# Two row gathers in flight instead of one, with a semaphore for each half of the samples

## The chip, the cores and the metric

The kernel runs on the eight cores of one Trainium2 chip. Each core takes an eighth of the batch (512 samples) and works alone, without talking to the others. The metric is the time of the whole launch on the device, in microseconds (us), which is that of the slowest core.

The engines of a core are called here by their names: TensorE (PE in the rows, PEld for its weight loads), VectorE (DVE), ScalarE (ACT), GpSimd (POOL) and SyncE (SP). They run side by side and meet only at semaphores.

## What is computed

The reference is an attentional factorization machine. For each sample, 40 indices pick 40 rows of 64 numbers (`V_table`) and 40 linear weights (`lin_table`):

```
linear_part = sum(lin_table[x], axis=1)
embd = V_table[x]                                  # batch x 40 x 64
pw = embd[:, :, None, :] * embd[:, None, :, :]     # all pairs of fields
h = relu(einsum('bijk,ka->bija', pw, W1) + b1)
scores = einsum('bija,ao->bijo', h, W2) + b2
probs = softmax(scores, axis=2)
weighted_embd = sum(sum(probs * pw, axis=2), axis=1)
out = sigmoid(linear_part + weighted_embd @ Wf + bf)
```

The batch is 4096, the type float32.

## The kernel before

**Samples.** A core's 512 samples are two groups (g = 0, 1) of two halves (h = 0, 1) of 128. A half fills the 128 partitions of a gathered row tile.

**Gathers.** One gather is an indirect DMA of 128 rows: for one field and one half it brings the 64 embedding values and the linear weight. A group needs 40 x 2 = 80 gathers, numbered r = 0..79, field r // 2, half r % 2; even r read the table `lin_first`, odd r `lin_last`, so the two are told apart in the rows. All 160 are issued by GpSimd in one queue, in order (line 257). Eight gathers make a block of four fields (m = 0..9), and each block of each group has one semaphore, `rows_there[g][m]`, which stands at 16 x 8 once all eight have landed.

**What GpSimd waits for.** Two things hold a gather back. In group 0, gathers 4 to 55 each wait until the gather just before has landed (`SINGLY`, lines 251 to 253): one in flight. Gathers 0 to 3 and 56 to 79 of group 0 and all of group 1 have no such wait. Besides, by the table `ASKED_AT`, each half block (4 gathers) waits until the steps ahead of a given one have been through their first matmul: in group 0 from gather 32 on (gathers 32, 36, 40, ... at steps 1, 3, 4, 6, 8, 10, 12, 14, 17, 19, 22, 24), and in group 1 gather 4e at step 26 + 2e, two gathers a step.

**Steps.** A group has 52 steps, numbered on through both groups (0 to 103). Most are a pair of blocks ("cross"), the rest pairs within blocks ("near", "far"). A cross step is a product on VectorE (line 445), 16 matmuls with W1 on TensorE (line 323, function `hidden`), two Relu calls on ScalarE (line 407), and 8 matmuls with W2 (line 338, `scores`), which TensorE does one step later. Four product buffers and two pairs of PSUM banks let VectorE run up to three steps ahead.

**Turns.** Before a block can be used, TensorE turns it (four transposes, line 275, `turn_fields`) and ScalarE copies it out (line 372). TensorE's program has each turn at a fixed place: behind `hidden` of a given step and ahead of `scores` of the step before it. For group 0 blocks 0 and 1 are turned ahead of all, blocks 2 to 9 at steps 1, 3, 7, 10, 15, 20, 29 and 37; for group 1 at steps 47, 48, 50, 52, 56, 60, ... 76. TensorE stands at a turn until the block's eight gathers have landed, and everything behind it stands too.

**The rest.** From step 78 on TensorE also computes Gram matrices of the samples (line 309) and turns their results (line 295). After the last step come the softmax and the sums of the last group, mostly on VectorE, and the output.

Of the kernel before, what the change touches and what calls it, by code (L numbers as in the profile page):

```python
# [27 lines left out]
HALVES = 2  # L28
FPC = BANK // P
# [5 lines left out]
HRING = 4  # L35
ZRING = 2
GRAM_ROWS = 12
SINGLY = (4, 56)


def steps_of(blocks):
# [21 lines left out]

def attentional_fm(nc, x_idx, lin_first, lin_last, W1, b1, W2, b2, Wf, bf, sorting, out):
    G, _, FH = x_idx.shape
    F = FH // HALVES
    K = W1.shape[0]
    ROW = K + 1
    BLOCKS = F // FPC
# [8 lines left out]
    with ExitStack() as ctx:  # L78
# [3 lines left out]
        def sem(name):  # L82
            return ctx.enter_context(nc.semaphore(name))
# [40 lines left out]
        slot_zero = sem("slot_zero")  # L124
        slot_ready = sem("slot_ready")
        idx_loaded = [sem(f"idx_loaded{g}") for g in range(G)]
        rows_there = [[sem(f"rows{g}_{m}") for m in range(BLOCKS)] for g in range(G)]
        turned = sem("turned")
        emptied_act = sem("emptied_act")
        emptied_dve = sem("emptied_dve")  # L130
# [31 lines left out]
        def units_before(step):  # L162

            return len([1 for g, k, _ in UNITS if g * NS + k < step])
# [33 lines left out]
        def turn_bank(n):  # L198
            return TURN_BANKS[n % 2]
# [19 lines left out]
        @block.sync  # L219
        def _(sp):  # L220
            def twice(t, columns):

                return bass.AP(tensor=t.tensor, offset=0, ap=[[0, HALVES], [columns, K], [1, columns]])

            sp.dma_start(idx[:, 0, :], x_idx[0]).then_inc(idx_loaded[0], 16)
            sp.dma_start(w1[:], twice(W1, K)).then_inc(w_loaded, 16)
            sp.dma_start(b1_col[:], twice(b1, 1)).then_inc(w_loaded, 16)
            sp.dma_start(w2_col[:], twice(W2, 1)).then_inc(w_loaded, 16)

            sp.wait_ge(rows_there[0][2], 16 * FPC * HALVES)  # L230
            for g in range(1, G):
                sp.dma_start(idx[:, g, :], x_idx[g]).then_inc(idx_loaded[g], 16)
            sp.dma_start(sorter[:], sorting).then_inc(more_loaded, 16)
            sp.dma_start(b2_col[:], b2.rearrange("(a o) -> a o", o=1).to_broadcast([P, 1])).then_inc(more_loaded, 16)
            sp.dma_start(wf_col[:], twice(Wf, 1)).then_inc(more_loaded, 16)
            sp.dma_start(bf_col[:], bf.rearrange("(a o) -> a o", o=1).to_broadcast([P, 1])).then_inc(more_loaded, 16)

            sp.wait_ge(y_ready, 1)
            sp.dma_start(out.rearrange("(c p) -> c p", p=P), y_rows[:]).then_inc(stored, 16)
            sp.wait_ge(stored, 16)  # L240

        @block.gpsimd
        def _(pool):
            nc.gpsimd.memset(ident[:], 0.0).then_inc(id_zero, 1)
            pool.wait_ge(id_zero, 1)
            nc.gpsimd.affine_select(out=ident[:], in_=ident[:], compare_op=ALU.not_equal, fill=1.0, base=0,
                                    pattern=[[-1, P]], channel_multiplier=1).then_inc(id_ready, 1)
            for g in range(G):
                pool.wait_ge(idx_loaded[g], 16)
                for r in range(FH):  # L250
                    if g == 0 and SINGLY[0] <= r < SINGLY[1]:

                        pool.wait_ge(rows_there[g][(r - 1) // (FPC * HALVES)], 16 * ((r - 1) % (FPC * HALVES) + 1))
                    if (g, r) in ASKED_AT:

                        pool.wait_ge(z_done, units_before(ASKED_AT[g, r]))
                    nc.gpsimd.indirect_dma_start(  # L257
                        out=raw[:, g, r // HALVES, ROW * (r % HALVES):ROW * (r % HALVES + 1)], out_offset=None,
                        in_=(lin_first, lin_last)[r % HALVES],
                        in_offset=bass.IndirectOffsetOnAxis(ap=idx[:, g, r:r + 1], axis=0)).then_inc(  # L260
                            rows_there[g][r // (FPC * HALVES)], 16)

        @block.tensor
        def _(pe):
            def bank_free(n):

                if n >= 2:
                    pe.wait_ge(emptied_act if by_act(ORDER[n - 2]) else emptied_dve, emptied_count(n - 2))

            def turn_fields(n):  # L270
                _, g, m = ORDER[n]
                bank_free(n)
                pe.wait_ge(rows_there[g][m], 16 * FPC * HALVES)
                for j in range(FPC):
                    mm = nc.tensor.transpose(ps[:, turn_bank(n), P * j:P * (j + 1)], raw[:, g, FPC * m + j, 1:1 + HALVES * K],  # L275
                                             ident[:])
                mm.then_inc(turned, 1)

            def turn_scores(n):
                _, g, b = ORDER[n]  # L280
                bank_free(n)
                pe.wait_ge(more_loaded, 16 * N_MORE)
                pe.wait_ge(scores_staged, g * NB + b + 1)
                for j in range(FPC):
                    mm = nc.tensor.matmul(ps[:, turn_bank(n), j:BANK:FPC], stage[:, P * j:P * (j + 1)], sorter[:], start=True,  # L285
                                          stop=True)
                mm.then_inc(turned, 1)
# [56 lines left out]
            for n in turns_at(-1, ("et",)):  # L344
                turn_fields(n)
            pe.wait_ge(w_loaded, 16 * N_WEIGHTS)
            pe.wait_ge(slot_ready, HALVES)
            for s in range(G * NS):
                hidden(*divmod(s, NS))
                for n in turns_at(s, ("block",)):  # L350
                    turn_scores(n)
                for n in turns_at(s, ("et",)):
                    turn_fields(n)
                parts = turns_at(s, ("gram",))
                if parts:
                    gram_part(*parts)
                for n in turns_at(s, ("dot",)):
                    turn_dots(n)
                if s > 0:
                    scores(*divmod(s - 1, NS))  # L360
# [68 lines left out]
        def _(dve):  # L429
# [28 lines left out]

            def linear_part(g):
                for m in range(BLOCKS):  # L460
                    dve.wait_ge(rows_there[g][m], 16 * FPC * HALVES)
                nc.vector.tensor_reduce(linear[:, HALVES * g:HALVES * (g + 1)],
                                        raw[:, g, :, 0:HALVES * ROW:HALVES * ROW - 1].rearrange("p f h -> p h f"), AX_X,
                                        ALU.add).then_inc(lin_done, 1)
# [111 lines left out]
            for s in range(LAST + 1):  # L576
                product(s)
                if s == FIRST[BLOCKS - 1] + 2:
                    linear_part(0)
                if s == NEXT_AT[BLOCKS - 1] + 2:  # L580
                    linear_part(1)
                for n in turns_at(s - AHEAD, ("block",)):
                    keep_scores(n)
                for n in turns_at(s - AHEAD, ("gram",)):
                    if not by_act(ORDER[n]):
                        keep_gram(n)
                for n in turns_at(s - AHEAD, ("dot",)):
                    keep_dots(n)
                n = s - GRAM_AT - 1
                if 0 <= n < len(GRAM_PARTS):  # L590
                    scale_part(n)
                if s == NS + 8:
                    soft_start(0, 0)
                if s == NS + 10:
                    soft_start(0, 1)
                if s == NS + 17:
                    soft_total(0, 0)
                if s == NS + 19:
                    soft_total(0, 1)
# [25 lines left out]
def build_program(shapes):  # L625
    nc = bass.Bass("TRN2", target_bir_lowering=False)
    args = [nc.dram_tensor(n, shape, dt, kind="ExternalInput").ap() for n, (shape, dt) in shapes.items()]
    groups = shapes["x_idx"][0][0]
    args.append(nc.dram_tensor("y", (groups * HALVES * P,), F32, kind="ExternalOutput").ap())
    attentional_fm(nc, *args)  # L630
    return nc
# [20 lines left out]
```

## Time and profile before

| | us |
|---|---|
| three runs, median (lowest to highest) | 558.53 (558.14 to 558.67) |
| the profiled execution, its own time | 558.29 |
| span of its slowest core (core 1) | 556.7 |
| shortest span (core 4) | 548.3 |
| core 1: TensorE busy with matmuls | 401.2 |
| core 1: VectorE busy | 315.5 |
| core 1: ScalarE busy | 252.2 |
| core 1: GpSimd busy | 218.5 |

The profiled execution's own time is 1.6 us above the span of its slowest core, the time around the program's first and last instruction. Spans and busy times come from the profile of that one execution. A core's granted clock is the share of the full TensorE clock (2.4 GHz) that it was allowed: 1.00 is 2.4 GHz, 0.50 is 1.2 GHz, and a stretch may also be granted 0.81.

### The profile page before, as it was taken

How to read it: one execution, taken by the hardware profiler on the slowest of the kernel's cores; microseconds unless marked ns; L12 is line 12 of the kernel's file. 1: busy time of each engine (PE TensorE's matmuls, PEld its weight loads, DVE VectorE, ACT ScalarE, POOL GpSimd, SP SyncE). 2: the span in 40 equal slices, each digit the busy share in tenths (PEclk: the TensorE clock that was granted, in tenths of full speed). 3: DMA queues.
4: the chain of work that ended last, by engine and by line, in shares of the span. 5: the costliest groups of instructions: out<-in, count | busy, mean ns of one | idle time of the engine just before them, and what ended most of it. 6: DMA issues, size and time to landing. Idle time of an engine off the chain costs nothing.

```text
span 556.7 us, 9667 instructions; the slowest of 8 cores (548.3 to 556.7 us)
## 1 busy us (share of the span) xinstructions
PE 401.2 (72%) x3721; PEld 130.5 (23%) x3721; DVE 315.5 (57%) x309; ACT 252.2 (45%) x257; POOL 218.5 (39%) x166
## 2 busy tenths in 40 slices
PE   0003251556274799999999899999999979999800
PEld 0001010111021222222222232223236635344200
DVE  0003030515063576667665365999988876777696
ACT  0101221242334366575664464787765535555612
POOL 4323333323233888888888357884000000000000
PEclk9999757595778788888888788999999989999965
DMA  1000010000000000100111001000000000000000
GB/s 17 10 12 10 10 18 10 11 12 8 13 11 10 18 18 19 21 18 19 22 19 24 14 16 20 14 17 11 1 2 4 4 2 4 1 1 1 1 1 0
DMA packets 6411, 6.13 MB, mean 11 GB/s; under 512 B 3676, under 2 KB 3808, under 8 KB 6368
## 3 DMA queue, kind: packets, MB, share of 16 engines
q0 software_dynamic: 5120, 5.34, 5.2%
q8 instruction: 32, 0.52, 0.4%
q1 hardware_dynamic: 1248, 0.19, 0.2%
q14 instruction: 11, 0.09, 0.1%
HBM read 5.51 MB, written 0.00 MB: 10 GB/s over the span
## 4 chain that ended last, share of the span: by engine, by line
PE 57%; DMA 25%; issue 9%; DVE 6%; another core or an unknown queue 1%; ACT 1%; POOL 1%; POOLq 0%; DVEq 0%; ACTq 0%
PE ps L323 32%; PE ps L338 16%; DMA raw<-lin_last,idx 13%; DMA raw<-lin_first,idx 12%; PE ps L309 4%; PE ps L295 2%; PE ps L275 1%; PE ps L285 1%; DVE dot L553 1%; ACT hid L407 1%; DVE summed L555 1%; DVE mx L538 1%; DVE total L546 1%; POOL raw L257 1%
## 5 line engine op out<-in xcount | busy, mean ns | idle before, releaser
L445 DVE TENSOR_TENSOR prod<-et 128x2048 f32<-128x2048 f32 x90 | 203.7, 2288 | 188.8 <-ACT et L372 148.4
L407 ACT ACTIVATE hid<-ps,b_col 128x1024 f32<-128x1024 f32 x206 | 221.8, 1117 | 146.7 <-PE ps L323 137.1
L323 PE MATMUL ps<-prod,w 64*64 64x512 f32 x1648 | 227.3, 671 | 10.8 <-DVE prod L445 7.4
L257 POOL DMA_INDIRECT raw<-lin_first,idx x80 | 118.3, 1479 | 89.7 <-DMA raw<-lin_last,idx 59.5
L257 POOL DMA_INDIRECT raw<-lin_last,idx x80 | 99.4, 1243 | 73.4 <-DMA raw<-lin_first,idx 55.6
L338 PE MATMUL ps<-hid,w_slot 128*32 128x512 f32 x824 | 127.2, 674 | 0.7 <-ACT hid L407 0.4
L323 PEld LDWEIGHTS ps<-prod,w 64*64 64x64 f32 x1648 | 57.9, 144 | 177.9 <-issue 176.8
L275 PE MATMUL ps<-ident,raw 128*128 128x128 f32 x80 | 16.9, 348 | 113.3 <-DMA raw<-lin_last,idx 113.3
L372 ACT COPY et<-ps 128x512 f32<-128x512 f32 x20 | 11.7, 583 | 93.5 <-PE ps L275 89.2
L275 PEld LDWEIGHTS ps<-ident,raw 128*128 128x128 f32 x80 | 10.9, 172 | 130.2 <-issue 130.2
L338 PEld LDWEIGHTS ps<-hid,w_slot 128*32 128x32 f32 x824 | 17.3, 112 | 65.8 <-issue 63.5
L309 PEld LDWEIGHTS ps<-scaled,et 64*40 64x40 f32 x1024 | 25.6, 192 | 8.3 <-issue 8.3
L309 PE MATMUL ps<-scaled,et 64*40 64x40 f32 x1024 | 25.1, 258 | 2.9 <-DVE table L520 2.9
L365 PE MATMUL ps<-ident,prob 128*4 128x128 f32 x1 | 0.4, 371 | 24.8 <-ACT prob L426 24.8
L473 DVE TENSOR_SCALAR scaled<-et,wf_col 128x960 f32<-128x960 f32 (+1 forms) x11 | 14.2, 1287 | 2.4 <-ACT et L372 2.4
L481 DVE COPY raw<-ps 104x480 f32<-104x480 f32 (+1 forms) x11 | 7.1, 642 | 13.1 <-PE ps L309 13.1
L393 ACT ACTIVATE table<-table 128x800 f32<-128x800 f32 (+2 forms) x8 | 6.7, 866 | 17.1 <-DVE table L541 17.1
L450 DVE TENSOR_TENSOR prod<-et 128x1024 f32<-128x1024 f32 x10 | 12.2, 1220 | 3.5 <-PE ps L323 3.5
L488 DVE COPY dot<-ps 128x320 f32<-128x320 f32 x20 | 9.4, 492 | 8.3 <-PE ps L295 8.3
L372 ACT ACT_TABLE_LOAD x1 | 1.3, 1283 | 23.8 <-PE ps L275 23.8
L295 PEld LDWEIGHTS ps<-ident,raw 104*128 104x128 f32 x80 | 9.7, 205 | 8.1 <-issue 8.1
L380 ACT COPY raw<-ps 104x480 f32<-104x480 f32 (+1 forms) x11 | 6.0, 546 | 12.1 <-PE ps L309 12.0
(36 smaller groups left out, 122.7 us busy)
## 6 DMA issues: line engine op xcount, KB each, us to landing
raw<-lin_first,idx POOLq DMA_INDIRECT x80, 2.4
raw<-lin_last,idx POOLq DMA_INDIRECT x80, 2.4
idx<-x_idx SPq DMA_DIRECT2D x2, 40.0 KB, 1.8
sorter<-sorting SPq DMA_DIRECT2D x1, 64.0 KB
w<-W SPq DMA_DIRECT2D x1, 32.0 KB
b_col<-b SPq DMA_DIRECT2D x2, 0.5 KB
w_col<-W SPq DMA_DIRECT2D x1, 0.5 KB
wf_col<-Wf SPq DMA_DIRECT2D x1, 0.5 KB
```

The lines of the kernel that those rows point to most:

```text
L257: nc.gpsimd.indirect_dma_start(out=raw[:, g, r // HALVES, ROW * (r % HALVES):ROW * (r % HALVES + 1)], out_offset=None, in_=(lin_first, lin ...
L275: mm = nc.tensor.transpose(ps[:, turn_bank(n), P * j:P * (j + 1)], raw[:, g, FPC * m + j, 1:1 + HALVES * K], ident[:])
L295: mm = nc.tensor.transpose(ps[:, turn_bank(n), P * j:P * j + GP], gram[h][0:GP, FPC * q + j:P * F:F], ident[0:GP, 0:GP])
L309: mm = nc.tensor.matmul(ps[GSTEP * g:GSTEP * g + F, turn_bank((first, second)[h]), F * r:F * (r + 1)], et[half, g, b + r:F * P:P], scaled[ ...
L323: mm = nc.tensor.matmul(ps[K * xy:K * (xy + 1), 2 * (u % ZRING) + h, :], w1[half, :], prod[half, (g * NS + k) % RING, q, :], start=True, s ...
L338: mm = nc.tensor.matmul(ps[32 * c:32 * c + 32, SCORE_BANKS[number % 2], :], w2_slot[:, 32 * t:32 * t + 32], hid[:, u % HRING, BANK * h:BAN ...
L372: nc.scalar.copy(et[:, g, BANK * m:BANK * (m + 1)], ps[:, turn_bank(n), :]).then_inc(emptied_act, 1)
L407: nc.scalar.activation(hid[:, u % HRING, :], z, ACT.Relu, bias=b1_col[:, 0:1]).then_inc(hid_ready, 1)
L445: ins = nc.vector.tensor_tensor(to.rearrange("p q (i x) -> p q i x", i=FPC), one.unsqueeze(1).to_broadcast([P, CHUNKS, FPC, P]), other.uns ...
L450: nc.vector.tensor_tensor(to[:, 0:2], both, both, ALU.mult)
L473: nc.vector.tensor_scalar(scaled[:, n % 2, :, 0:rows, :], et[:].rearrange("p g (f b) -> p g b f", b=P)[:, :, b:b + rows, :], wf_col[:, 0:1 ...
L488: nc.vector.tensor_copy(dot[:, :, h, FPC * q:FPC * (q + 1), :], src).then_inc(emptied_dve, 1)
```

## The change

In place of the one-in-flight wait of gathers 4 to 55 of group 0, every gather from r = 2 on, in both groups, waits until gather r - 2 has landed. Two gathers can then be under way. To tell which of the two has landed, each block has a semaphore for each half: the even and the odd gathers count up separately. Who needs a whole block (SyncE, `turn_fields`, `linear_part`) waits for both. `ASKED_AT` and all other orders stay.

```
-SINGLY = (4, 56)
+IN_FLIGHT = 2
...
-        rows_there = [[sem(f"rows{g}_{m}") for m in range(BLOCKS)] for g in range(G)]
+        rows_there = [[[sem(f"rows{g}_{m}_{h}") for h in range(HALVES)] for m in range(BLOCKS)] for g in range(G)]
...
-            sp.wait_ge(rows_there[0][2], 16 * FPC * HALVES)
+            for h in range(HALVES):
+                sp.wait_ge(rows_there[0][2][h], 16 * FPC)
...
-                    if g == 0 and SINGLY[0] <= r < SINGLY[1]:
-
-                        pool.wait_ge(rows_there[g][(r - 1) // (FPC * HALVES)], 16 * ((r - 1) % (FPC * HALVES) + 1))
+                    if r >= IN_FLIGHT:
+
+                        e = r - IN_FLIGHT
+                        pool.wait_ge(rows_there[g][e // (FPC * HALVES)][e % HALVES], 16 * (e // HALVES % FPC + 1))
...
-                            rows_there[g][r // (FPC * HALVES)], 16)
+                            rows_there[g][r // (FPC * HALVES)][r % HALVES], 16)
...
-                pe.wait_ge(rows_there[g][m], 16 * FPC * HALVES)
+                for h in range(HALVES):
+                    pe.wait_ge(rows_there[g][m][h], 16 * FPC)
...
-                    dve.wait_ge(rows_there[g][m], 16 * FPC * HALVES)
+                    for h in range(HALVES):
+                        dve.wait_ge(rows_there[g][m][h], 16 * FPC)
```

## Rows read from the trace of the kernel before

**Rows 1.** Spans and mean granted clock of three of the eight cores.
```profile
core 1: 556.7 us, clock 0.849
core 2: 556.5 us, clock 0.872
...
core 7: 550.2 us, clock 0.849
```

**Rows 2.** Waits of core 1: who waited for what, total us, times, longest.
```profile
PE ps L275 <- DMA raw<-lin_last,idx: 113.3, 7, 24.5
...
POOL raw L257 <- DMA raw<-lin_last,idx: 59.5, 26, 3.0
```

**Rows 3.** Chain that ended last, core 1, first 12 us: start, length, what.
```profile
7.54 2.39 DMA raw<-lin_last,idx
...
9.97 0.72 issue
```

**Rows 4.** Timeline of core 1, GpSimd: start, length, instruction, idle before and releaser.
```profile
5.11 0.94 POOL L257 DMA_INDIRECT raw<-lin_last,idx  x1 [0.27 <-issue]
...
163.25 2.15 POOL L257 DMA_INDIRECT raw<-lin_first,idx  x1 [2.25 <-DMA raw<-lin_last,idx]
167.61 2.21 POOL L257 DMA_INDIRECT raw<-lin_last,idx  x1 [2.20 <-DMA raw<-lin_first,idx]
```

**Rows 5.** Timeline of core 7, TensorE: the turns of blocks 1 to 6 of group 0.
```profile
48.05 1.09 PE L275 MATMUL ps<-ident,raw 128*128 128x128 f32 x4 [24.27 <-DMA raw<-lin_last,idx]
...
73.86 1.08 PE L275 MATMUL ps<-ident,raw 128*128 128x128 f32 x4 [15.42 <-DMA raw<-lin_last,idx]
...
101.45 1.09 PE L275 MATMUL ps<-ident,raw 128*128 128x128 f32 x4 [16.21 <-DMA raw<-lin_last,idx]
...
128.35 1.09 PE L275 MATMUL ps<-ident,raw 128*128 128x128 f32 x4 [9.89 <-DMA raw<-lin_last,idx]
...
155.80 1.08 PE L275 MATMUL ps<-ident,raw 128*128 128x128 f32 x4 [13.11 <-DMA raw<-lin_last,idx]
...
183.90 1.09 PE L275 MATMUL ps<-ident,raw 128*128 128x128 f32 x4 [10.47 <-DMA raw<-lin_last,idx]
```

**Rows 6.** Timeline of core 7, GpSimd: the last gather of block 6.
```profile
181.36 0.94 POOL L257 DMA_INDIRECT raw<-lin_last,idx  x1 [2.14 <-DMA raw<-lin_first,idx]
```

**Rows 7.** Windows of core 7: PE, PEld, DVE, ACT, POOL busy; clock; DMA share, GB/s.
```profile
188.00:192.00 4.00, 4.00 (x36) 0.91 (x28) 4.00 (x3) 2.92 (x4) 3.46 (x3) 0.92 0.08 14
...
196.00:350.00 154.00, 154.00 (x1060) 38.07 (x1056) 105.07 (x92) 95.70 (x95) 123.28 (x85) 0.81 0.10 19
...
358.00:440.00 82.00, 82.00 (x1232) 34.44 (x1224) 70.44 (x65) 57.34 (x61) 11.62 (x8) 1.00 0.03 6
```

**Rows 8.** Timeline of core 1 in steady steps at granted clock 0.81.
```profile
288.05 2.29 DVE L445 TENSOR_TENSOR prod<-et 128x2048 f32<-128x2048 f32 x1 [1.17 <-PE ps L323]
...
289.18 1.98 POOL L257 DMA_INDIRECT raw<-lin_first,idx  x1 [0.27 <-issue]
...
291.51 2.29 DVE L445 TENSOR_TENSOR prod<-et 128x2048 f32<-128x2048 f32 x1 [1.17 <-PE ps L323]
```

**Rows 9.** Timeline of core 2 in steady steps at granted clock 1.00.
```profile
268.48 2.57 POOL L257 DMA_INDIRECT raw<-lin_last,idx  x1 [0.30 <-issue]
```

**Rows 10.** Windows of core 2, gathers alone: GpSimd busy (count), clock, DMA share, GB/s.
```profile
202.00:274.00 72.00, 62.17 (x33) 1.00 0.09 17
284.00:322.00 38.00, 29.16 (x30) 0.64 0.14 26
```

**Rows 11.** Windows of core 2, all engines, columns as in rows 7.
```profile
284.00:330.00 46.00, 26.18 (x128) 6.90 (x120) 9.16 (x16) 11.55 (x13) 29.46 (x31) 0.63 0.12 22
```

**Rows 12.** Timeline of core 1 where ScalarE waits on what no row explains.
```profile
308.19 0.94 POOL L257 DMA_INDIRECT raw<-lin_last,idx  x1 [0.27 <-issue]
...
311.59 2.12 ACT L407 ACTIVATE hid<-ps,b_col 128x1024 f32<-128x1024 f32 x2 [4.60 <-remote]
```

**Rows 13.** Windows of core 7, gathers alone, columns as in rows 10.
```profile
196.00:298.00 102.00, 86.84 (x57) 0.81 0.10 20
```

## The prediction

> **What bounds the kernel now.** Start with the list of cores: spans of 550.2 to 556.7 us, so whatever counts happens alike on each [rows 1]. Next the chain that ended last: in its first third it is gathers and little else, after that TensorE. The list of waits says the same from TensorE's side: seven turns waited 113.3 us in all for rows, and GpSimd waited again and again for a landing (26 times on odd gathers alone) [rows 2]. So there are two stages. Up to the turn of block 6 of group 0 (at 183.90 on core 7 [rows 5]) one-at-a-time gathers set the pace; from there on TensorE works without a pause worth the name (154.00 of 154 us busy, then 82.00 of 82 [rows 7]). The change acts on the first stage, and it can give back only as much as TensorE's own work there allows.
>
> **The pace of gathers, before.** A gather lands 2.39 us after its start, and GpSimd starts the next 0.02 + 0.72 us behind that [rows 3]: 3.15 us from start to start. Of this 0.94 is the instruction; so the next start is 0.94 + 2.21. A gather that lasts longer passes it on: 2.15 + 2.21 = 4.36, and 163.25 + 4.36 = 167.61, as the rows have it [rows 4]. Two gathers without a wait between them lie 0.94 + 0.27 = 1.21 apart [rows 4, 8].
>
> **The pace after.** Gather r starts at the later of start(r-2) + 3.15 and start(r-1) + 1.21. Since 2 x 1.21 = 2.42 is under 3.15, the first decides: two gathers each 3.15 us, 1.575 each. Could two under way land later than one? Core 2 issued 30 in 38 us, 1.27 each, at a DMA share of 0.14 [rows 10], so the DMA engines are far from full, and I take the landing as unchanged. The bounds are 1.27 (what GpSimd alone can do) and 3.15 (nothing gained); 1.575 follows from the rule and both its terms are rows. The doubled semaphores cost nothing on the path: each waiting engine gets one more wait instruction, in the shade of the last landing.
>
> **When the blocks arrive.** Gather 1 starts at 5.11 [rows 4]; odd gather r then starts at 5.11 + 3.15 x (r-1)/2, and its block is turned 183.90 - 181.36 = 2.54 later [rows 5, 6]. Last gathers 15, 23, 31, 39, 47, 55 give blocks 1 to 6 at 29.7, 42.3, 54.9, 67.5, 80.1 and 92.7 us. In dense steps a gather that meets a VectorE product stretches (below), which may add a few us to the last two.
>
> **When TensorE gets through them.** Here the trace of before can be used again as it stands: between two turns TensorE does the same work as after. That work ran from a turn to the start of the idle time ahead of the next one [rows 5]: block 1: 73.86 - 15.42 - 48.05 = 10.4; block 2: 101.45 - 16.21 - 73.86 = 11.4; block 3: 128.35 - 9.89 - 101.45 = 17.0; block 4: 155.80 - 13.11 - 128.35 = 14.3; block 5: 183.90 - 10.47 - 155.80 = 17.6. Each block's turn is now at the later of its arrival and the end of the work before: 29.7; then 40.1 against 42.3, so 42.3; 53.7 against 54.9, so 54.9; 71.9 against 67.5, so 71.9; 86.2 against 80.1, so 86.2; 103.8 against 92.7, so 103.8. From block 4 on TensorE is the bound and faster gathers would bring nothing. The turn of block 6 moves from 183.9 to 103.8: **80.1 us less**. The last row itself comes 183.9 - 92.7 = 91 us sooner; the 11 us between are rows that lie ready.
>
> **The later rows of group 0.** Gathers 56 to 79 had no wait of their own and now have one, and `ASKED_AT` holds them too. Gather 56 could start at 92 by pace and needs step 11 through its first matmul, which TensorE reaches at about 93: the two meet. The last rows of block 7 are asked for at step 14 (about 100 us), need 4 x 1.575 + 2.5 = 9 us, and are turned at step 20, some 17 us later. Nothing is exposed: 8 us to spare.
>
> **The clock.** Core 7 was granted 0.92 on average between 188 and 192 us, when it had just become dense, 0.81 from 196 to 350 and 1.00 from 358 on, though just as busy: a stretch of some 160 us at 0.81 [rows 7]. After the change TensorE is dense from about 75 us, so I expect the same stretch to begin there, 27 us of it ahead of block 6's turn. Behind that turn 27 us less run at 0.81, which is 27 x 0.19 = 5.1 us. Against it stands that my segments for blocks 4 and 5 were measured at 0.50 to 1.00 and not at 0.81; the slow first steps in them and the missing fast ones cancel to within 3 us.
>
> The Trainium skill (TensorE: Matmul & The Clock Gate, in the part on what is actually happening) says that a peak-current limit takes a die to 13/16 of the clock once three of its cores run dense matmuls, "and holds it while the load lasts". The 13/16 is the 0.81 of the rows; that it holds while the load lasts they contradict [rows 7]. What it would give is rival 3.
>
> **Sum.** Core 7: 550.2 - 80.1 - 5.1 = 465.0. The slowest core, core 1, was 6.5 us behind it [rows 1]; in the part where gathers ran without any limit, ScalarE stood 4.60 us for a matmul result that came late [rows 12], and of that kind is its whole lag (rival 2). A limit of two removes the dense run of gathers it needs, so I count no lag. With 1.6 us around the span: **466.6, say 467 us**. The profiled execution (558.29) lay 0.2 us below the median of the runs, which is no correction worth making; about 0.2% is what a measurement of this kernel can tell from no change.
>
> **GpSimd in dense steps.** A gather that starts while a product runs ends 0.8 us after the product does: 288.05 + 2.29 = 290.34, the gather ends at 291.17 [rows 8]. At granted 0.81 a step lasts 3.46 and fits two gathers (57 in 102 us, 1.79 each [rows 13]), what `ASKED_AT` wants. With the new wait a stretched gather allows the next but one only after 1.98 + 2.21 = 4.19, against 3.46 for two gathers; because the other of the pair is short (3.15) the pair still fits, with less than 0.3 us to spare. At 1.00 a step lasts 2.9 and the gather 2.57 [rows 9]; there 33 went in 72 us, or 1.4 per step [rows 10].
>
> The Trainium skill (GPSIMD Engine Reference, Key points) puts this as a shared SBUF interface that contends with VectorE instructions "in a 2-port perf mode or with two SBUF inputs"; the product has two SBUF inputs, and the trace agrees with 1.98 and 2.57 in place of 0.94. It speaks against the change in so far as faster gathers only run into products sooner; its outcome is rival 1.
>
> **The rivals.**
>
> *1. GpSimd becomes the bound.* When the clock goes back to 1.00, now at step 48 or so, 36 gathers of group 1 are left for the 28 steps up to the last turn. At 1.4 per step 39 fit. If the new wait makes it one per step, 8 are short, and TensorE stands 8 x 1.6 = 13 us, at the turns of blocks 7 to 9: 480 us. For it: the thin margin of the pair. Against: a standing TensorE leaves VectorE idle, and then gathers are short again. 10%.
>
> *2. Late semaphores.* On core 2, from 284 to 322 us, 30 gathers went one each 1.27 us, and TensorE was busy for only 26.18 of 46 us at a granted 0.63 [rows 10, 11], with waits whose releaser had long been done; core 1 had a short run of the same [rows 12]. At 1.79 per gather nothing of it shows (core 7, TensorE 154.00 of 154 [rows 7, 13]). The new 1.575 lies between, nearer to the clean one, and each start hangs on a landing, so that it can't run away. If it still happens, at the change of groups or in the first 70 us, it costs between core 1's 6.5 and core 2's 46 - 26.18 = 20 us: 474 to 487. 14%.
>
> *3. The clock stays at 0.81 to the end.* Of the 465 us some 200 behind the stretch would then be at 0.81: 200 x (1/0.8125 - 1) = 46 us, 513. Against it: 82 us at 1.00 under full load [rows 7]. 6%.
>
> *4. Nothing gained.* Two in flight land one behind the other, 3.15 us per gather: 558. Against: rows 10. 2%.
>
> *5. Slower.* Late semaphores take hold as soon as gathers go at 1.575. In its bad stretch core 2 lost 20 of 46 us. It becomes slower than before only if more than 92 us are lost, 36% of the 160 x 1.575 = 252 us in which gathers run; at core 2's rate, 43%, it would be 108, so 575. It would have to start at this pace in every stretch. 2%.
>
> **How the numbers follow.** My forecast, 66%: 467, its own range 457 (a TensorE without the early 0.50 stretches, no 0.81 stretch on top) to 474 (gathers of blocks 4 to 6 stretched by products, landing a little later). Low end of the range 456; upwards it takes in rivals 1 and 2 and stops at 490, leaving out 3 to 5 and a sliver below. Faster by over 0.2%: all but rivals 4 and 5, 0.96; within 0.2%: 0.02; slower: 0.02.
>
> **What the profile after would show.** Gathers of the first 30 us in pairs, 1.21 and 1.94 apart. TensorE's waits for rows down from 113 us to about 32 (17.1 ahead of block 0, 11 ahead of block 1, 2 and 1 ahead of blocks 2 and 3); no idle time ahead of the turns of blocks 4, 5 and 6; the turn of block 6 near 104 us. The 0.81 stretch beginning near 80 and over by 245 us. Group 1's turns without a wait; no stretch like that of core 2. Wrong would be: a landing above 2.4 us; TensorE pausing beside idle VectorE while gathers run; a second stretch at 0.81.

## The result, and the profile after

The changed kernel took 500.76 us (median of 3 runs, 500.04 to 504.29) against 558.53 before: ratio 0.896, 95% interval 0.8934 to 0.8986. It is 58 us faster where 91 were forecast; 467 was too low by 34 us and the range (456 to 490) did not hold it. In some executions all cores of one half of the chip were granted a lower clock and took longer (the 504.29 has cores 4 to 7 at 498 to 503 us and 0.80 to 0.82); ratios and intervals leave them out. Line numbers are two or three higher than before: gathers L259, turns L278, slot matmuls L326, hidden layer L410, products L448.

The list of cores comes first, since the cores are no longer alike:

```profile
core 0: 497.5 us, clock 0.865
...
core 3: 478.3 us, clock 0.925
core 4: 483.0 us, clock 0.922
...
core 7: 498.4 us, clock 0.862
```

Before they lay within 8.4 us (548.3 to 556.7; the 550.2 to 556.7 of the prediction are those of three cores [rows 1]). Now cores 0, 1, 6 and 7 need 494 to 498 us and cores 2 to 5 need 478 to 484, with a granted clock 0.06 apart. The windows of core 7 (busy time of TensorE, its weight loads, VectorE, ScalarE and GpSimd; clock; DMA share; GB/s) show when:

```profile
87.00:216.00 129.00, 127.09 (x1052) 34.65 (x1052) 99.79 (x93) 92.23 (x93) 101.41 (x57) 1.00 0.09 16
220.00:296.00 76.00, 59.12 (x404) 15.90 (x408) 45.05 (x36) 37.81 (x39) 52.81 (x38) 0.84 0.10 18
308.00:386.00 78.00, 75.89 (x1088) 31.90 (x1080) 56.28 (x68) 42.58 (x44) 16.65 (x13) 0.81 0.04 8
391.00:455.00 64.00, 64.00 (x668) 26.35 (x672) 42.67 (x40) 31.98 (x31) 0.00 (x0) 0.81 0.01 2
458.00:472.00 14.00, 12.17 (x96) 4.00 (x92) 9.48 (x12) 9.78 (x11) 0.00 (x0) 1.00 0.00 1
```

The stretch at 0.81 is again some 160 us long (297 to 457 us) [rows 7], but it lies at the end, and cores 2 to 5 have none. Between 220 and 296 us TensorE is busy for only 59.12 of 76. The waits of core 7 say on what:

```profile
PE ps L278 <- DMA raw<-lin_last,idx: 62.7, 11, 17.4
...
POOL raw L259 <- DMA raw<-lin_first,idx: 32.7, 31, 1.9
...
POOL raw L259 <- DMA raw<-lin_last,idx: 24.5, 20, 2.1
```

TensorE's 113.3 us in seven turns (core 1 [rows 2]) became 62.7 in eleven on core 7; about 32 were forecast. Its timeline has the turns one by one: blocks 2 to 6 of group 0, then five of those of group 1.

```profile
45.47 1.09 PE L278 MATMUL ps<-ident,raw 128*128 128x128 f32 x4 [4.70 <-DMA raw<-lin_last,idx]
...
61.58 1.08 PE L278 MATMUL ps<-ident,raw 128*128 128x128 f32 x4 [5.31 <-DMA raw<-lin_last,idx]
...
78.50 0.66 PE L278 MATMUL ps<-ident,raw 128*128 128x128 f32 x4
...
92.30 0.66 PE L278 MATMUL ps<-ident,raw 128*128 128x128 f32 x4
...
107.97 0.63 PE L278 MATMUL ps<-ident,raw 128*128 128x128 f32 x4 [0.56 <-DMA raw<-lin_last,idx]
...
221.07 1.09 PE L278 MATMUL ps<-ident,raw 128*128 128x128 f32 x4 [4.33 <-DMA raw<-lin_last,idx]
...
235.32 1.09 PE L278 MATMUL ps<-ident,raw 128*128 128x128 f32 x4 [5.85 <-DMA raw<-lin_last,idx]
...
267.21 0.63 PE L278 MATMUL ps<-ident,raw 128*128 128x128 f32 x4 [3.97 <-DMA raw<-lin_last,idx]
...
286.97 1.08 PE L278 MATMUL ps<-ident,raw 128*128 128x128 f32 x4 [6.00 <-DMA raw<-lin_last,idx]
...
304.01 0.72 PE L278 MATMUL ps<-ident,raw 128*128 128x128 f32 x4 [1.56 <-DMA raw<-lin_last,idx]
```

Read it in two parts. In the first the forecast holds: block 6 is turned at 107.97 us instead of 183.90 [rows 5] (forecast 103.8). In the second TensorE stands ahead of turns that did not wait on this core before, 21.7 us in all (4.33 + 5.85 + 3.97 + 6.00 + 1.56). From the turn of block 6 to the end core 7 took 366.3 us before (550.2 - 183.9); forecast were 361.2 (465.0 - 103.8), measured 390.4 (498.4 - 107.97). So the miss of 33.4 us on this core's span is 4.2 in the first part and 29.2 in the second. Why the second part is slow is seen in the timeline of GpSimd and VectorE, first at the start, then in steady steps behind 134 us:

```profile
3.71 1.10 POOL L259 DMA_INDIRECT raw<-lin_first,idx  x1 [1.94 <-DMA idx<-x_idx]
5.08 0.94 POOL L259 DMA_INDIRECT raw<-lin_last,idx  x1 [0.27 <-issue]
7.15 0.94 POOL L259 DMA_INDIRECT raw<-lin_first,idx  x1 [1.14 <-DMA raw<-lin_first,idx]
8.37 0.94 POOL L259 DMA_INDIRECT raw<-lin_last,idx  x1 [0.27 <-issue]
...
134.77 2.29 DVE L448 TENSOR_TENSOR prod<-et 128x2048 f32<-128x2048 f32 x1 [0.58 <-PE ps L326]
135.28 2.60 POOL L259 DMA_INDIRECT raw<-lin_first,idx  x1 [0.27 <-issue]
137.65 2.29 DVE L448 TENSOR_TENSOR prod<-et 128x2048 f32<-128x2048 f32 x1 [0.58 <-PE ps L326]
138.15 2.61 POOL L259 DMA_INDIRECT raw<-lin_last,idx  x1 [0.27 <-issue]
```

The first four are the pairs of the start. The rest is a lock-step: the product ends at 137.06 (134.77 + 2.29), the gather at 137.88, which is 0.82 later and already 0.23 into the next product; so the next gather, 0.27 behind, meets that product too. One gather goes per step of 2.87 us for as long as that lasts: each core had two such runs, of five to seven gathers, ahead of group 1's turns, and more gathers went between them. How many went in all is in the windows of core 7 from the turn of block 6 to the first turn of group 1 (32 steps), gathers alone, after and before:

```profile
108.00:205.80 97.80, 79.14 (x42) 1.00 0.08 15
...
184.00:300.90 116.90, 99.35 (x66) 0.81 0.11 20
```

So 1.3 gathers a step at full clock with the limit of two, where the kernel before had 2.1 a step at 0.81 with none.

### The profile page after: what moved, and what is told of

Read it like the earlier page. It is cut to its first block, busy times and chain, and to the rows that moved or that the text cites. A ratio compares the mean times of both kernels' runs of the same rounds, so it can differ in the third digit from the quotient of the medians.

```text
span 498.4 us, 9812 instructions; the slowest of 8 cores (478.3 to 498.4 us)
## 1 busy us (share of the span) xinstructions
PE 396.2 (79%) x3721; PEld 129.7 (26%) x3721; DVE 315.7 (63%) x309; ACT 251.8 (51%) x257; POOL 236.2 (47%) x166
## 4 chain that ended last, share of the span: by engine, by line
PE 48%; DMA 23%; issue 15%; DVE 7%; POOL 6%; ACT 1%; POOLq 0%; DVEq 0%; ACTq 0%
PE ps L326 26%; DMA raw<-lin_first,idx 13%; PE ps L341 13%; DMA raw<-lin_last,idx 10%; POOL raw L259 6%; PE ps L312 5%; PE ps L298 2%; DVE dot L557 1%; PE ps L278 1%; PE ps L288 1%; DVE prod L448 1%; DVE summed L559 1%; DVE mx L542 1%; DVE total L550 1%; DVE table L516 0%
## 5 line engine op out<-in xcount | busy, mean ns | idle before, releaser
L410 ACT ACTIVATE hid<-ps,b_col 128x1024 f32<-128x1024 f32 x206 | 221.2, 1116 | 142.2 <-PE ps L326 142.0
L448 DVE TENSOR_TENSOR prod<-et 128x2048 f32<-128x2048 f32 x90 | 203.7, 2287 | 108.0 <-ACT et L375 92.8
L326 PE MATMUL ps<-prod,w 64*64 64x512 f32 x1648 | 226.5, 669 | 8.9 <-DVE prod L448 8.9
L259 POOL DMA_INDIRECT raw<-lin_first,idx x80 | 122.5, 1531 | 55.9 <-DMA raw<-lin_first,idx 30.7
L259 POOL DMA_INDIRECT raw<-lin_last,idx x80 | 113.0, 1413 | 40.0 <-issue 21.1
L341 PE MATMUL ps<-hid,w_slot 128*32 128x512 f32 x824 | 124.4, 672 | 0.4 <-ACT hid L410 0.4
L326 PEld LDWEIGHTS ps<-prod,w 64*64 64x64 f32 x1648 | 58.6, 144 | 174.7 <-issue 172.6
L278 PE MATMUL ps<-ident,raw 128*128 128x128 f32 x80 | 16.3, 339 | 62.7 <-DMA raw<-lin_last,idx 62.7
L278 PEld LDWEIGHTS ps<-ident,raw 128*128 128x128 f32 x80 | 10.6, 169 | 78.6 <-issue 78.6
L390 ACT ACTIVATE stage<-ps,b_col 128x512 f32<-128x512 f32 x8 | 5.5, 688 | 14.2 <-PE ps L341 14.2
```

Of the source, the lines that this page charges most:

```text
L259: nc.gpsimd.indirect_dma_start(out=raw[:, g, r // HALVES, ROW * (r % HALVES):ROW * (r % HALVES + 1)], out_offset=None, in_=(lin_first, lin ...
L326: mm = nc.tensor.matmul(ps[K * xy:K * (xy + 1), 2 * (u % ZRING) + h, :], w1[half, :], prod[half, (g * NS + k) % RING, q, :], start=True, s ...
L341: mm = nc.tensor.matmul(ps[32 * c:32 * c + 32, SCORE_BANKS[number % 2], :], w2_slot[:, 32 * t:32 * t + 32], hid[:, u % HRING, BANK * h:BAN ...
L410: nc.scalar.activation(hid[:, u % HRING, :], z, ACT.Relu, bias=b1_col[:, 0:1]).then_inc(hid_ready, 1)
L448: ins = nc.vector.tensor_tensor(to.rearrange("p q (i x) -> p q i x", i=FPC), one.unsqueeze(1).to_broadcast([P, CHUNKS, FPC, P]), other.uns ...
```

## The experiments

Each is the changed kernel with one edit, unless said otherwise. The first four ran on one chip, the next four on another and the last two on a third; the kernel before took 562.25, 560.62 and 560.6 us there. Where cores 4 to 7 of a kernel take longer than cores 0 to 3, both are told.

**Two in flight in group 1 only, one in group 0 as before.**

```diff
-                    if r >= IN_FLIGHT:
+                    if g == 0 and 4 <= r < 56:
+                        pool.wait_ge(rows_there[g][(r - 1) // (FPC * HALVES)][(r - 1) % HALVES],
+                                     16 * ((r - 1) // HALVES % FPC + 1))
+                    elif r >= IN_FLIGHT:
```

> Gathers 4 to 55 of group 0 one at a time, as in the kernel before; the limit of two everywhere else (gathers 56 to 79 and group 1). If the gain all comes from the first stage: it is gone, 548 to 560. Theory L: the dense run of gathers on cores 1 to 3 is gone, so spans of all cores with a 0.81 stretch lie at 549 to 552 and the time at 551 to 554. Without theory L, and if the new wait alone slows group 1: 560 to 575.

567.93 us (565.46 to 569.07, 4 runs), 5.7 over the 562.25 that the kernel before took on that chip. TensorE's waits for rows on core 7:

```profile
PE ps L280 <- DMA raw<-lin_last,idx: 149.3, 14, 25.1
```

That is 36 us more than the 113.3 of core 1 before, and twice as many waits [rows 2]: group 1's turns stand as in the changed kernel (8.57, 5.40 and 6.12 us are the longest). So the gain is gone, and all of it had come from the first stage. The 5.7 us understate what the rest of the kernel loses. No core of this execution had a 0.81 stretch. From the turn of block 6 (189.7 us) core 7 took 376.7 us, against 366.3 for the core 7 of the kernel before, which had 160 us at 0.81, worth 30; at like clock some 40 us are lost (an estimate, as the two profiles are of different chips). The experiments below tell how much of that is the limit's.

**Limit of two in group 0 only.** Group 1 gathers as freely as in the kernel before.

```diff
-                    if r >= IN_FLIGHT:
+                    if g == 0 and r >= IN_FLIGHT:
```

> The limit of two in flight only in group 0; group 1's gathers go without a wait for a landing. Theory A with the new wait as part of it (GpSimd stood 31 us on landings between 125 and 345 us): rows arrive sooner, waits for rows in group 1 fall from 22 to about 8 us, time 485 to 495. Theory L (gathers without pause delay TensorE's semaphores, as on core 2 of the kernel before): the gain is eaten, 500 to 520, with cores where TensorE and VectorE both stand for more than 5 us while GpSimd issues each 1.25 us. Theories B and C: 500.

488.39 us (485.83 to 506.49, 6 runs). The chip falls in two halves:

```profile
core 0: 466.3 us, clock 0.931
...
core 4: 485.1 us, clock 0.905
core 5: 483.8 us, clock 0.912
```

Cores 0 to 3 (463 to 468 us) gain some 16 us on the changed kernel's cores without a 0.81 stretch (478 to 484). TensorE of core 0 still stood 15.4 us ahead of group 1's turns, where theory A had 8. Cores 4 to 7 lose the gain again, as rival 2 had it, so that the time in theory A's range is made up of both theories. TensorE of core 5, where 29 gathers went in 34 us (208.5 to 242.5):

```profile
220.25 1.98 PE L326 MATMUL ps<-prod,w 64*64 64x512 f32 x8 [4.78 <-issue]
248.93 2.04 PE L288 MATMUL ps<-sorter,stage 128*128 128x128 f32 x8 [26.70 <-ACT stage L390]
```

It stood for 26.70 us while ScalarE waited on something whose releaser had long been done (28.1 us ahead of L390). Cores 0 to 3 had shorter dense runs, 7 gathers at most but one of 8, and no such stand.

**No asking times.** `ASKED_AT` is ignored, the limit of two stands in both groups.

```diff
-                    if (g, r) in ASKED_AT:
+                    if False:
```

> The waits of GpSimd for steps (the table of when rows are asked for) are left out; two in flight stays. Theory A: they held GpSimd for about 3 us in all in the changed kernel, so 496 to 502. Theory B: TensorE's waits for rows in group 1 vanish, 470 to 482.

492.04 us (489.08 to 496.18, 4 runs); no core had a 0.81 stretch (clocks 0.915 to 0.930), and spans of 478 to 495 us are those of the changed kernel without it, or worse; both forecasts (496 to 502, 470 to 482) missed, the first because it had reckoned with the stretch. Core 5 still waited for rows 77.7 us in 15 turns. Rows are not late because they are asked for late.

**Products in two halves.** The same VectorE work in two instructions per step of 128x1024 in place of one of 128x2048.

```diff
-                    ins = nc.vector.tensor_tensor(to..., [P, CHUNKS, FPC, P] ..., ALU.mult)
+                    for c in range(0, CHUNKS, 2):
+                        ins = nc.vector.tensor_tensor(to[:, c:c + 2]..., [P, 2, FPC, P] ..., ALU.mult)
```

> Each cross product of VectorE is cut into two instructions of half the size; all else as in the changed kernel. Theory A (GpSimd is held by VectorE: a gather that starts inside a product gets on only when that product instruction ends, so at granted 1.00 one gather goes per step): twice as many ends of instructions, so two gathers per step, TensorE's waits for rows behind 200 us (22 us on the slowest core) go to under 5, time 470 to 480. Theory B (rows are asked for too late by the table of steps) and theory C (only the 0.81 stretch behind 297 us made it slow): no gain, 500 to 506, for VectorE only has more instructions.

468.46 us (467.49 to 470.04, 4 runs; before on that chip 562.25), spans of 458.6 to 468.5. Gathers beside products now take 2.0 us instead of 2.6 (core 2, where five halves in a row took 5.75 us):

```profile
121.71 5.75 DVE L449 TENSOR_TENSOR prod<-et 128x1024 f32<-128x1024 f32 x5
121.73 2.01 POOL L259 DMA_INDIRECT raw<-lin_last,idx  x1 [0.31 <-issue]
124.05 1.97 POOL L259 DMA_INDIRECT raw<-lin_first,idx  x1 [0.30 <-issue]
126.32 1.97 POOL L259 DMA_INDIRECT raw<-lin_last,idx  x1 [0.30 <-issue]
```

The stands ahead of group 1's turns fell to 4.33, 2.43, 2.71, 3.27 and 2.51 us, 15.3 in all on the slowest core, from 23 to 31 on the changed kernel's cores without a 0.81 stretch. They are not gone: theory A had the direction, but its "under 5" and its 470 to 480 both missed. Against those cores the spans are some 18 us shorter, and nearly all of it lies behind block 6, which was turned at 106 to 110 us for 108 to 112. Core 0 started 49 gathers in the 32 steps that had 42. This edit leaves VectorE's work and TensorE's signals as they were and changes how long a gather is held, so the hold was a bound.

**The changed kernel again**, on the chip of the next three, unedited.

> The changed kernel itself, beside the others on their chip. Where all cores are granted 1.00 from about 90 us on, theory A (rows of group 1 come too slowly on every core) leaves spans of 478 to 490 and a time of 484 to 494; with a 0.81 stretch on some cores those cores lie some 15 us above the rest. If leaving out the waits for steps was worth more than 3 us, this kernel lies above 495 with no 0.81 stretch on its slowest core.

503.01 us (499.82 to 503.51, 4 runs), ratio 0.897 (0.8926 to 0.9018). In the profile cores 0, 1, 6 and 7 had the 0.81 stretch (497 to 501 us), cores 2 to 5 not (479 to 488); in another run all eight had it, and the time was the same, 499.82. The stretch falls on pairs of cores, not on the same ones in each run, and costs about 15 us here.

**Three in flight**, with four semaphores for each block, so that a count still names one gather.

```diff
-IN_FLIGHT = 2
+IN_FLIGHT = 3
+LANES = 4
-                                          rows_there[g][...][r % HALVES]
+                                          rows_there[g][...][r % LANES]
```

> Three gathers in flight, with four semaphores to a block. A landing plus the start behind it takes 3.15 us, so with three under way GpSimd's own 1.21 us sets the pace when VectorE stands. Theory L by pace (semaphores of TensorE come late once gathers go each 1.21 us for some ten in a row): it returns on part of the cores, those at 482 to 506, and the time is there. Theory L by number (more than three unlanded gathers are needed): no core stands beside idle VectorE for more than 5 us, waits for rows in group 1 fall to under 10 us, time 466 to 474.

485.59 us (484.1 to 490.2, 5 runs), ratio 0.867 (0.8634 to 0.8714). In the profiled execution cores 0 to 3 took 462 to 466 us with a 0.81 stretch (268 to 425 us, TensorE busy for 154.31 of 157); cores 0 to 3 without it took 444 to 452 in other runs. Cores 4 to 7 took 480 to 489: there TensorE stood for 13.5 us at 37.8 us of core 5, behind a run of 20 gathers in the first 27 us. That is theory L by pace.

**Halved products, no limit in group 1**, and **halved products, three in flight**: two of the edits above together.

> Products cut in two as in e3_split, and no limit in group 1. Theory A: rows of group 1 lie ready before they are needed, so neither engine stands at the turns there, 456 to 464. Theory L: if VectorE stands for long enough anywhere in group 1 with gathers left to go, a dense run of gathers starts and 15 to 25 us are lost, 475 to 490.

484.19 us (477.63 to 489.03, 6 runs): cores 0 to 3 took 442.7 to 446.6 us, cores 4 to 7 469.1 to 478.5.

> Products cut in two and three in flight in both groups. Theory A: GpSimd's waits for a landing go from 50 us to under 15, rows of group 1 are ready, 456 to 464. Theory L by pace: as for e5_split_free, 475 to 490, and worse in the first stage, where VectorE stands between blocks.

481.2 us (476.69 to 484.06, 6 runs). Both times are those of theory L. Cores of the kernel with three in flight:

```profile
core 0: 429.6 us, clock 0.959
...
core 5: 475.1 us, clock 0.950
```

and TensorE and ScalarE of its core 5:

```profile
35.76 1.99 PE L327 MATMUL ps<-prod,w 64*64 64x512 f32 x8 [2.99 <-ACT hid L411]
51.05 1.99 PE L327 MATMUL ps<-prod,w 64*64 64x512 f32 x8 [13.31 <-ACT hid L411]
...
49.69 1.11 ACT L411 ACTIVATE hid<-ps,b_col 128x1024 f32<-128x1024 f32 x1 [14.18 <-remote]
```

ScalarE sat 14.18 us for a matmul of TensorE that had ended 12 us before (35.76 + 1.99 = 37.75, and it started at 49.69); the 20 dense gathers had ended at 27 us. Cores 0 to 3 issued 20 gathers at the same pace (1.22 to 1.26 us) in the same stretch, with nothing of the kind. Long waits of this kind were seen only with nine or more dense gathers in a row, but these are not enough: on that chip they struck cores 4 to 7 alone, in the kernel before cores 1 to 3 alone. What picks the cores was not found.

**Products in quarters.**

```diff
-                    for c in range(0, CHUNKS, 2):
+                    for c in range(CHUNKS):
```

> The changed kernel with each cross product cut into four VectorE instructions of 128x512 in place of one of 128x2048. Limit of two and asking times stay. Theory A (a gather that starts beside a product ends 0.8 us after the instruction, and that sets the pace of group 1): with two pieces the stands ahead of group 1's turns fell to 2.4 to 4.3 us each and the median to 468.5. With four pieces a gather is let go within about 0.6 + 0.8 us, two fit a step of 2.9 us easily if the landing still allows them; the stands nearly vanish: 455 to 466 us. Rival (the limit of two with its landing of 2.2 us after each gather is what is left in group 1, not the product's length): same as with two pieces, 466 to 471, with stands as long. Against both: more and shorter VectorE instructions make a step VectorE-bound only if four pieces take over 2.9 us together; at 0.65 us each they take 2.6.

467.18 us (465.68 to 469.8, 4 runs), ratio 0.8335 (0.8296 to 0.8374): no better than halves. On core 4:

```profile
275.43 0.94 POOL L259 DMA_INDIRECT raw<-lin_first,idx  x1 [0.31 <-issue]
277.75 14.20 POOL L259 DMA_INDIRECT raw<-lin_last,idx  x1 [1.38 <-issue]
...
276.60 14.54 DVE L449 TENSOR_TENSOR prod<-et 128x512 f32<-128x512 f32 x24
...
303.36 1.09 PE L278 MATMUL ps<-ident,raw 128*128 128x128 f32 x4 [11.96 <-DMA raw<-lin_last,idx]
```

Most gathers take 0.94 to 1.4 us here, as they should if the length of the product were all. But one took 14.20 us: it began 1.15 us into a row of twenty-four quarter products without a pause between them and ended at 291.95, 0.81 behind the end of the row (291.14); TensorE stood 11.96 us for its rows. Each core of this execution has at least one gather of 9.7 us or more; with halves and the limit of two none is longer than 2.8. On cores 1 and 7 the longest ended inside the row, 1.8 us ahead of its end, and other gathers beside such rows were not held. So a gather is not always let go at the next end of an instruction; what picks those that are held was not found. The time is the rival's (466 to 471), but neither theory of the expectation foresaw this.

**Halved products, no asking times.**

> Products in two pieces, limit of two, and no asking times at all. If the stands that are left in group 1 of the split kernel come from rows asked for too late, taking the asks away lets the rows run ahead during dense steps and the time falls to 455 to 465 us, with no dense runs of gathers, as the limit of two stands. If they come from the gathers' own pace beside the products, nothing changes: 466 to 471. Late semaphores are not expected by either, since no gather can start less than 1.6 us after the last but one on average; if they come, 475 or more on one die.

476.87 us (475.48 to 481.71, 4 runs): above both forecasts, and in the place of the late semaphores that the expectation had named for 475 or more. These were not the cause (waits of the kind reached 2.8 us, on cores 5 to 7); a 0.81 stretch was. Without it the cores took what halved products take with asking times, so earlier asking gains nothing. Windows of core 2 and then of core 4:

```profile
86.00:228.00 142.00, 142.00 (x984) 34.11 (x980) 97.09 (x118) 88.67 (x86) 94.41 (x76) 0.81 0.12 19
232.00:355.00 123.00, 123.00 (x1559) 46.43 (x1552) 112.14 (x135) 87.29 (x92) 57.13 (x37) 1.00 0.07 12
```

```profile
271.00:360.00 89.00, 88.50 (x1180) 34.85 (x1177) 67.59 (x80) 52.32 (x56) 24.49 (x20) 0.81 0.06 10
371.00:419.00 48.00, 48.00 (x544) 20.18 (x544) 31.72 (x38) 24.30 (x24) 0.00 (x0) 0.81 0.01 2
```

Cores 0, 1, 6 and 7 of this execution had no such stretch and took 460.9 to 463.7 us. Cores 2 and 3 had it from 70 to 230 us and took 464.7 and 465.1; cores 4 and 5 from 258 to 420 us and took 473.9 and 473.3. Some 160 us at 0.81 should cost 30 (160 x 0.19). Early, it costs 3, because group 1's rows get ahead: TensorE of core 2 waited for rows 35.7 us in 4 turns, core 0's 53.3 in 12. Late, where most rows have landed, it costs 12. This was seen with halved products alone.

## Why the prediction was wrong, step by step

**Right.** The pace: pairs 3.2 to 3.4 us apart (3.71, 7.15; 5.08, 8.37) for 3.15. The arrival of blocks: 45.47 and 61.58 for 42.3 and 54.9, so up to 6.7 us late (gathers beside the first products took 2.35 and 2.82 us, which the prediction had allowed for in the last blocks alone), and made up to 4.2 at block 6. That TensorE is the bound from block 4 on: its turns at 78.50 and 92.30 wait for nothing. That asking times cost nothing: without them the spans were the same. That the doubled semaphores cost nothing is not shown: with one gather in flight they started 3.25 us apart beside 3.15 before, but on another chip.

**Wrong, and the cause: "GpSimd in dense steps", and with it the size of rival 1.** The step had every piece: the hold until 0.8 us behind the product, the 4.19 us that a stretched gather imposes, the 2.57 us of a gather at full clock. It then asked whether a pair fits in a step at the clock of 0.81, found 0.3 us to spare, and let full clock begin at step 48 only. In fact core 7 had full clock from 87 to about 220 us, and a step was 2.87 us long. At the turn of block 6, 57 gathers had started and 103 were left for the 61 steps up to the last turn, 1.7 a step; 1.3 a step went. The prediction's 1.4 from core 2 [rows 10] was near that, but it was held only against the last 36 gathers in 28 steps, with all the steps ahead of them counted as slow ones that pass two. "Group 1's turns without a wait" was thus a term put at nothing. Rival 1 got 13 us and 10%; its mechanism is what happened, on all cores. On the cores without a 0.81 stretch the part behind block 6 took 369 to 375 us (core 3: 478.3 - 109.1; core 4: 483.0 - 107.6). The prediction's own terms give 336 at full clock, 361.2 less the 133 us x 0.19 = 25 of the stretch that it put there. So its price was 33 to 39 us. That full clock makes a kernel wait more was not followed to its end: VectorE's pause between products shrinks from 1.17 us [rows 8] to 0.58, and that pause is all in which a gather runs freely.

The Trainium skill (GPSIMD Engine Reference, Key points) has VectorE instructions with two SBUF inputs contend with GpSimd; the gather of 2.60 us beside 0.94 agrees with it, and it was rightly read as speaking against the change.

The experiments cut the cost in two. On cores without a 0.81 stretch and without late semaphores: changed kernel 478 to 488 us in its two profiles, 482 in the mean; hold shortened (halved products) 459 to 468, 463 in the mean; limit lifted in group 1 463 to 468, 465 in the mean; both 443 to 447, 445 in the mean. So the hold and the wait for the last but one landing cost some 19 and 17 us there, and they add to 37. The second can be counted in the changed kernel too. The waits of core 7's GpSimd between 125 and 345 us, all at gathers that waited for no landing in the kernel before:

```profile
POOL raw L259 <- DMA raw<-lin_first,idx: 17.9, 17, 1.5
POOL raw L259 <- DMA raw<-lin_last,idx: 13.5, 10, 2.1
```

That is 31.4 us in 27 waits; the prediction had looked for it in the pair's 0.3 us alone.

**Wrong: where the 0.81 stretch lies.** Its length was right, its place was not: 297 to 457 us instead of 75 to 240, and on only some cores. Had it come early it might have hidden much of the first error: cores 2 and 3 of the last experiment took 464.7 and 465.1 us with it at 70 to 230, and stood at no turn of group 1. That these are the prediction's 465.0 is in part chance, as their products were halved; for whole products and the limit of two an early stretch was never seen, and this stays an argument. What starts the stretch stays open; in the changed kernel TensorE was as dense from 87 us on as later.

The Trainium skill (TensorE: Matmul & The Clock Gate, Seeing it yourself, where the sentence stands that the prediction quotes from that page) takes a whole die to 13/16 and holds it there while the load lasts. This case's traces differ: core 4 of the last experiment was busy for 48.00 us of 48 at 0.81 and stood at 1.00 from 422 us on, still busy for 22.60 us of 24, and cores 2 and 3 had the stretch without cores 0 and 1 of their die.

**The other rivals.** Rival 2 did not occur with the limit of two, on any core of the two profiles of the changed kernel, and occurred in every kernel without it in group 1 or with three in flight: the pace of 1.6 to 1.7 us per gather is on the clean side. Rivals 3 to 5 are out: full clock returned, two gathers did land side by side, and the kernel became faster. The lag of the slowest core, counted as none, is the 15 us of the clock.

Without the stretch the prediction's sum would be 465 - 25 = 440 us; cores 0 to 3 with halved products and no limit in group 1, whose first stage is that of the changed kernel, took 443 to 447, and 336 to 338 of it behind block 6 (core 0: 446.6 - 108.3; core 2: 444.6 - 108.5) for 336. So TensorE's own work was sized well.

**Best version.** Halved or quartered products with the limit of two: 468.5 and 467.2 us, ratio 0.83 to the kernel before. Cores 0 to 3 reached 428 to 430 us with halves and three in flight; in these runs the late semaphores on the other half of the chip kept the launch from it.

## What to carry to other kernels

A wait that fixes a stage in which one engine idles is also in force where the engines are dense: price it there with the shortest step, at full clock, not with the step seen under a reduced clock. When an instruction of one engine is held by another engine's, the other's pause is the resource; count how many starts fit in the pauses before and after. If a change is bounded at both ends by such a limit, try shortening the blocking instruction first, and look for starts that an unbroken row of the pieces holds up; whether a pause between the pieces helps was not tried.

## What the runs showed of the hardware

- A gather on GpSimd that starts beside a VectorE product with two inputs ends 0.82 us behind it (2.60 us for 0.94). With two pieces of 1.15 us it ends behind a piece (1.97 to 2.01 us); with four pieces of 0.61 us most take 0.94 to 1.4, but on each core at least one was held for 9.7 us or more beside an unbroken row of products, the longest 14.20 us, to the end of twenty-four. So these two engines do not meet at semaphores alone.
- Between 9 and 30 gathers at 1.21 to 1.28 us each came with waits between other engines that ended up to 12 us (ScalarE for TensorE) and more after their releaser, and with stands of TensorE of 13 to 27 us. It struck cores 1 to 3 on the chip of the kernel before and cores 4 to 7 on two other chips; on the last of these cores 0 to 3, at the same pace for 20 gathers, kept time.
- A stretch at 0.81 lasted some 160 us wherever its end could be seen (begun at 70, 192, 258, 265 and 297 us), came on pairs of cores or on none, and cost 3 to 15 us of the end.
